# A graph network's last two stages: where three of four row scatters run, which engine adds two tables, and where a scan's data lie

## The edit

Of the four scatters of a chunk, one (`Y_EARLY`) stays in stage five; the other three are issued after all adds, while the other engines go on with stage six. For that, the scaled y1 rows stay in `xl`. In the first stage a small table `need_i` is made, which holds for each group of nodes and each of four semaphores how many scatters must have landed before that group of y1 may be loaded; SyncE reads it with `value_load`. In stage six TensorE adds the two tables with identity matmuls into PSUM, VectorE adds y1 in place of GpSimd, and there are five buffers in place of eight. The scan of stage five reads its data from a PSUM bank that ScalarE fills; TensorE transposes the rows before they are scaled, and the edge weight takes up the scale.

```diff
@@ SyncE, stage six
-            def load_f(n, k, u):
-                stored(sp, f_out[u], n, k, depth=F_DEEP)
-                sp.nop(nofuse=True)
-                for q, t in enumerate((y1_d, agg_d[0], agg_d[1])):
-                    sp.dma_start(grp[u][q][0:parts_of(n), :], group(t, n)).then_inc(f_in[u], 16)
+            for q in range(2):
+                sp.wait_ge(q3["d_add"][q], 32 * NCH)
+            def load_sums(n):
+                u = n % F_DEEP
+                if n >= F_DEEP:
+                    sp.wait_ge(f_out[u], 16 * (n // F_DEEP))
+                for q in range(2):
+                    sp.dma_start(grp[u][1 + q][0:parts_of(n), :], group(agg_d[q], n)).then_inc(f_in[u], 16)
+            def load_y(n):
+                rows_in = [sp.value_load(need_i[0:1, q * (NG + 1) + n:q * (NG + 1) + n + 1],
...
+                for q in range(4):
+                    sp.wait_ge(q3["d_y"][q], rows_in[q])
+                    sp.nop(nofuse=True)
+                u = n % F_DEEP
+                sp.dma_start(grp[u][0][0:parts_of(n), :], group(y1_d, n)).then_inc(f_yin[u], 16)
+            slots(NG + 1, [(load_sums, 0), (load_y, 1)])
@@ buffers of stage six
-        F_DEEP = 8
-        stats = [psum[:, u, 0:8 * NPP] for u in range(F_DEEP)]
+        F_DEEP = 5
+        grp = [[carve(NPP * F), carve(NPP * G), carve(NPP * G)] for _ in range(F_DEEP)]
+        stats = [carve(8 * NPP) for _ in range(F_DEEP)]
+        f_psum = [psum[:, 2 * q:2 * q + 2, :].rearrange("p b (k f) -> p (b k) f", f=F) for q in range(4)]
@@ GpSimd, stage five and six
             for n in range(NCH + Z_LATE):
                 m = n - Z_LATE
...
-                for j in (0, 2):
-                    if m >= 0:
-                        add(m, j)
-                        add(m, j + 1)
-                    if n < NCH:
-                        scatter(n, j)
-                        scatter(n, j + 1)
+                    add(m, 0)
+                    add(m, 1)
+                if n < NCH:
+                    gp.wait_ge(q3["y_ready"], 3 * n + 3)
+                    for j in range(Y_EARLY):
+                        scatter(at_chunk(3, n), j, q3["d_y"][at_chunk(3, n) % 4])
+                if m >= 0:
+                    add(m, 2)
+                    add(m, 3)
+            gp.nop(nofuse=True).then_inc(phase_done, 1)
+            for chunk in range(NCH):
+                gp.wait_ge(q3["d_y"][chunk % 4], 16 * Y_EARLY * uses(chunk % 4) + 16 * (TPC - Y_EARLY) * (chunk // 4))
+                for j in range(Y_EARLY, TPC):
+                    scatter(chunk, j, q3["d_y"][chunk % 4])
...
-            stepped(gp, [(residual_f, 2), (sum_f, 0)], NG + 1, F_DEEP)
@@ ScalarE and VectorE, stage five
+            def fill3(n, k, u):
+                act.wait_ge(q3["d_in"][u], 48 * k + 48)
+                freed(act, q3["scan"], n, depth=1)
+                act.nop(nofuse=True)
+                act.activation(p_s3[0:F, :], pl[u][0:F, :], ACT.Copy).then_inc(q3["fill"], 1)
-                scan(3, fs[w], fs[1 - w], pl[u], sn[u], n, q3["scan"])
+                scan(3, fs[w], fs[1 - w], p_s3, sn[u], n, q3["scan"])
...
-                v.tensor_tensor(byf(yy[u]), byf(yy[u]), spread(st3[w][:, 3 * TPC:4 * TPC], F), ALU.mult).then_inc(q3["y_ready"], 1)
+                v.tensor_tensor(wf3[u], st3[w][:, 3 * TPC:4 * TPC], cols(ew, 3, n), ALU.mult).then_inc(q3["y_ready"], 1)
+                v.tensor_tensor(xl_at(3, n), byf(yy[u]), spread(st3[w][:, 3 * TPC:4 * TPC], F), ALU.mult).then_inc(q3["y_ready"], 1)
@@ TensorE, stage six
+            def sum_f(n):
+                u, m = n % F_DEEP, parts_of(n)
+                pe.wait_ge(f_in[u], 32 * (n // F_DEEP) + 32)
+                if n >= 4:
+                    pe.wait_ge(f_y, 2 * (n - 4) + 2)
+                for h in range(2):
+                    at = h * (NPP // 2)
+                    for q in range(2):
+                        last = nc.tensor.matmul(f_psum[n % 4][0:m, at:at + NPP // 2, :], ident[0:m, 0:m],
+                                                byf(grp[u][1 + q], G)[0:m, at:at + NPP // 2, 0:F], start=q == 0, stop=q == 1)
+                last.then_inc(f_sum, 1)
@@ VectorE, stage six
+            def mean_f(n):
+                u, m = n % F_DEEP, parts_of(n)
+                mean = stats[u][0:m, 6 * NPP:7 * NPP].unsqueeze(2)
+                ve.wait_ge(f_in[u], 32 * (n // F_DEEP) + 32)
+                v.tensor_tensor(mean, byf(grp[u][1], G)[0:m, :, F:G], byf(grp[u][2], G)[0:m, :, F:G], ALU.add).then_inc(f_mean, 1)
...
+            def residual_f(n):
+                u, m = n % F_DEEP, parts_of(n)
+                av = f_psum[n % 4][0:m]
+                ve.wait_ge(f_yin[u], 16 * (n // F_DEEP) + 16)
+                ve.wait_ge(f_unit, 3 * n + 3)
+                v.tensor_tensor(av, av, byf(grp[u][0])[0:m], ALU.add).then_inc(f_h, 1)
...
-            stepped(ve, [(unit_f, 1), (scale_f, 3), (variance_f, 2), (norm_f, 0)], NG + 1, F_DEEP)
+            slots(NG + 1, [(unit_f, 1), (residual_f, 1), (scale_f, 3), (variance_f, 2), (mean_f, 0), (norm_f, 0)])
```

More of the change, by code:

```diff
@@ L57 @@
 Z_LATE = 3
+Y_EARLY = 1
 DUMMY = N + 1
@@ L160, in build @@
         eps_ln = sb("eps_ln", [P, 1])
+        need_i = sb("need_i", [1, 4 * (NG + 1)], I32)
         zero = sb("zero", [P, 1])
@@ L180, in build @@
         a_gm, a_sum, a_inv = psum[:, 7, 0:NPP * 16], psum[:, 7, 256:256 + NPP], psum[:, 7, 256 + NPP:256 + 2 * NPP]
+        p_b3, p_s3 = psum[:, 6, :], psum[:, 7, :]
         gm = [psum[:, 7, 288 + q * TPC * 16:288 + (q + 1) * TPC * 16] for q in range(2)]
@@ L214, in build @@
         zero_row = carve(HI)
+        n_slot = carve(4).bitcast(I32)
+        n_slotf = carve(4)
+        n_first = carve(NG + 1)
+        n_firstd = carve(1)[0:NCH, :]
         place[0] = 0
@@ L245, in build @@
         add_i = [carve(TPC).bitcast(I32) for _ in range(4)]
+        wf3 = [carve(TPC) for _ in range(4)]
         place[0] = before_p3
         a_h, a_c, a_s, a_st = (carve(width) for width in (NPP * F, NPP * F, NPP * F, NPP * 2))
-        F_DEEP = 8
[L256 to L259, removed]
-        stats = [psum[:, u, 0:8 * NPP] for u in range(F_DEEP)]
+        F_DEEP = 5
+        place[0] = 0
+        grp = [[carve(NPP * F), carve(NPP * G), carve(NPP * G)] for _ in range(F_DEEP)]
+        stats = [carve(8 * NPP) for _ in range(F_DEEP)]
+        f_psum = [psum[:, 2 * q:2 * q + 2, :].rearrange("p b (k f) -> p (b k) f", f=F) for q in range(4)]
         def fx3(u):
@@ L360, in build, with slots @@
         q12[1].update(sems("q1", "fb_ready ts_ready", "", ""))
-        q3 = sems("q3", "scan gb_ready gmax sub sq var std y_ready yt_ready yts z_ready zs eq eqc "
+        q3 = sems("q3", "fill scan gb_ready gmax sub sq var std y_ready yt_ready yts z_ready zs eq eqc "
                   "add_i sum_ready ga_ready", "d_add", "d_in d_y")
-        f_in, f_out = ([sem(f"f_{t}{u}") for u in range(F_DEEP)] for t in ("in", "out"))
+        f_in, f_yin, f_out = ([sem(f"f_{t}{u}") for u in range(F_DEEP)] for t in ("in", "yin", "out"))
+        n_made, f_mean = sem("n_made"), sem("f_mean")
         f_sum, f_sq1, f_nrm, f_std1, f_unit, f_h, f_sq2, f_var, f_std2, f_y = (
             sem(f"f_{t}") for t in ("sum", "sq1", "nrm", "std1", "unit", "h", "sq2", "var", "std2", "y"))
+        def slots(total, stages):
+            for step in range(total + max(late for _, late in stages)):
+                for fn, late in stages:
+                    if 0 <= step - late < total:
+                        fn(step - late)
         block = ctx.enter_context(nc.Block())
@@ L451, in _ @@
             phase_end(sp, 5)
-            def load_f(n, k, u):
-                stored(sp, f_out[u], n, k, depth=F_DEEP)
-                sp.nop(nofuse=True)
-                for q, t in enumerate((y1_d, agg_d[0], agg_d[1])):
-                    sp.dma_start(grp[u][q][0:parts_of(n), :], group(t, n)).then_inc(f_in[u], 16)
-            stepped(sp, [(load_f, 0)], NG + 1, F_DEEP)
+            for q in range(2):
[8 more added lines that the diff above has]
+                rows_in = [sp.value_load(need_i[0:1, q * (NG + 1) + n:q * (NG + 1) + n + 1],
+                                         min_val=16 * uses(q) * Y_EARLY + 16 * (TPC - Y_EARLY),
+                                         max_val=16 * TPC * uses(q)) for q in range(4)]
+                for q in range(4):
[4 more added lines that the diff above has]
+            slots(NG + 1, [(load_sums, 0), (load_y, 1)])
             phase_end(sp, 6)
@@ L488, in _ @@
             iota(zero_row, [[0, Z_RUN], [P, Z_BLOCKS]], ZROW, 1)
+            iota(n_slot, [[-1, 4]], 4, 1)
+            iota(n_first, [[GR, NG + 1]], GR, 0)
             gp.wait_ge(c_dst, 1)
@@ L543, in add, with scatter @@
                                       ga[m % 4][:, j * G:(j + 1) * G], None, compute_op=ALU.add).then_inc(q3["d_add"][j % 2], 16)
[L545 to L548, removed]
+            def scatter(chunk, j, done):
```

(128 more changed lines are left out.)

## The program it belongs to

```python
# x (100000, 64); 50000 edges (src, dst) sorted by dst; dst = 100000 * uniform ** 2
def _edge_conv(x, src, dst, W, b, n_nodes):
    feat = jnp.concatenate([x[dst], x[src] - x[dst]], axis=-1)
    msg = jax.nn.relu(feat @ W + b)
    agg = jax.ops.segment_max(msg, dst, num_segments=n_nodes)
    return jnp.where(jnp.isfinite(agg), agg, 0.0)

def L0(x):                       # three times
    for W, b in ((W0, b0), (W1, b1), (W2, b2)):
        x = jnp.concatenate([x, _edge_conv(x, src, dst, W, b, n)], axis=-1)
    return jnp.max(x.reshape(n, 64, 4), axis=-1)

def L1(x):
    agg = jax.ops.segment_sum(edge_weight[:, None] * x[dst], src, num_segments=n)
    out = agg @ weight + bias
    return out / jnp.maximum(jnp.linalg.norm(out, axis=-1, keepdims=True), 1e-12)

y1 = _layernorm(x + L0(x))
return _layernorm(y1 + L1(y1))
```

## The kernel as it stood

| what | value |
|---|---|
| median of three runs | 3729.68 us (3728.72 to 3734.95) |
| the profiled execution's own time | 3737.34 us |
| its span | 3735.5 us |
| busy: PE, DVE, ACT, POOL | 50%, 60%, 23%, 75% of the span |
| chain that ended last, by engine | POOL 52%, issue 23%, PE 8%, DMA 7%, DVE 7% |
| chain that ended last, POOL's lines | L499 27%, L542 17%, L547 8% |
| first scatter of stage five, last add of stage five | start at 2091.36 us; end at 3409.31 us |
| 2500 to 3000 us: DVE busy, POOL busy, granted clock, DMA share | 231.55 us, 409.96 us, 0.50, 0.35 |
| 3500 to 3600 us: DVE busy, POOL busy, DMA share | 92.82 us, 77.72 us, 0.99 |
| two pieces of the chain in stage six | a load of a table 5.25 us, a store of the output 7.25 us |
| repeat of VectorE's scaling pass (L1364) in stage six | every 5.75 us |

### One profiled run, no edit

How to read it: one execution, slowest core, us unless ns; L and a number is a source line. 1 busy time by engine, 2 the same in 40 slices (tenths; PEclk the granted TensorE clock), 3 DMA queues, 4 the chain that set the end, 5 groups by cost and what they waited for, 6 DMA issues and landing times.

```text
span 3735.5 us, 45186 instructions
## 1 busy us (share of the span) xinstructions
PE 1853.9 (50%) x7096; PEld 980.7 (26%) x7096; DVE 2240.7 (60%) x4346; ACT 863.5 (23%) x1716; POOL 2810.4 (75%) x2465
## 2 busy tenths in 40 slices
PE   4980006777767777688888633333333333330000
PEld 1220002222233333332332433333333333330000
DVE  5990007777757777677778744444444444442996
ACT  0003305555533333211111111111111111111432
POOL 5777767777757777677777588888888888887775
PEclk9995558888878888866666555555555555555555
DMA  4619926666668877767777433333333333325995
GB/s 170 217 60 350 318 60 178 190 180 179 188 162 207 212 200 212 183 202 212 206 210 214 101 58 57 58 58 57 54 54 56 56 55 55 53 32 173 367 373 201
DMA packets 547303, 581.75 MB, mean 156 GB/s; under 512 B 332692, under 2 KB 351039, under 8 KB 547246
## 3 DMA queue, kind: packets, MB, share of 16 engines
q1 hardware_dynamic: 215530, 247.18, 22.0%
q10 hardware_dynamic: 212548, 260.06, 20.6%
q0 software_dynamic: 119168, 73.96, 14.1%
HBM read 336.87 MB, written 235.06 MB: 153 GB/s over the span
## 4 chain that ended last, share of the span: by engine, by line
POOL 52%; issue 23%; PE 8%; DMA 7%; DVE 7%; POOLq 1%; ACT 1%; SPq 1%; ACTq 0%; DVEq 0%
POOL work L499 27%; POOL agg L542 17%; POOL y_d L547 8%; PE psum L986 2%; PE psum L985 2%; PE psum L974 2%; DMA work<-table,first_g 2%; DMA work<-xpos,src_g 1%; DVE psum L1356 1%; DVE psum L1341 1%; PE psum L947 1%; DMA xl<-agg 1%; DMA work<-table,last_g 1%; POOLq L187 1%; DMA work<-in_x_dram 1%
## 5 line engine op out<-in xcount | busy, mean ns | idle before, releaser
L542 POOL DMA_INDIRECT agg<-work x392 | 667.0, 1702 | 119.9 <-issue 119.9
L1209 DVE TENSOR_TENSOR_SCAN work<-work,psum 64x512 f32<-64x512 f32 x485 | 606.4, 1266 | 166.9 <-PE psum L986 124.9
L947 PE MATMUL psum<-ident,work 64*128 64x64 f32 x1960 | 243.8, 265 | 781.2 <-DVE work L1209 778.1
L547 POOL DMA_INDIRECT y_d<-work,dst_s x392 | 411.9, 1051 | 149.8 <-issue 118.2
L499 POOL DMA_INDIRECT work<-in_x_dram,dst_g x392 | 382.9, 977 | 143.1 <-issue 118.9
L499 POOL DMA_INDIRECT work<-table,last_g x392 | 374.1, 954 | 139.5 <-issue 116.1
L499 POOL DMA_INDIRECT work<-xpos,src_g x392 | 374.1, 954 | 133.6 <-issue 109.7
L499 POOL DMA_INDIRECT work<-table,first_g x392 | 374.2, 955 | 133.3 <-issue 115.0
L947 PEld LDWEIGHTS psum<-ident,work 64*128 64x128 f32 x1960 | 184.1, 166 | 1101.3 <-issue 1101.3
L1313 DVE TENSOR_TENSOR work<-src_f,work 128x4 int32<-128x4 f32 x98 | 17.5, 179 | 540.3 <-DMA agg<-work 539.2
L985 PE MATMUL psum<-work,ident 128*128 128x512 f32 (+1 forms) x392 | 283.9, 815 | 29.4 <-DVE work L1209 28.7
(11 more groups left out here) (144 smaller groups left out, 3423.2 us busy)
## 6 DMA issues: line engine op xcount, KB each, us to landing
work<-same_d SPq DMA_DIRECT2D x392, 128.0 KB, 3.1
xl<-agg SPq DMA_DIRECT2D x96, 520.0 KB, 8.0
work<-in_x_dram ACTq DMA_DIRECT2D x72, 512.0 KB, 5.3
agg<-fill ACTq DMA_DIRECT2D x49, 520.0 KB
agg<-fill ACTq DMA_DIRECT2D x98, 260.0 KB
xpos<-work ACTq DMA_DIRECT2D x48, 528.0 KB, 5.0
part_d<-work ACTq DMA_DIRECT2D x98, 256.0 KB
table<-work ACTq DMA_DIRECT2D x196, 128.0 KB
```

The lines of the kernel that those rows point to most:

```text
L542: gp.indirect_dma_start(agg_d[j % 2][:, :], bass.IndirectOffsetOnAxis(ap=add_i[m % 4][:, j:j + 1], axis=0), ga[m % 4][:, j * G:(j + 1) * G ...
L547: gp.indirect_dma_start(y1_d[:, :], index(dst_s, 3, n, j), yy[u][:, j * F:(j + 1) * F], None, bounds_check=N - 1, oob_is_err=False).then_i ...
L947: last = nc.tensor.transpose(bank[:, j * F:(j + 1) * F], rows_t[0:F, j * P:(j + 1) * P], ident[0:F, 0:F])
L1209: v.tensor_tensor_scan(back(out_[0:F, :], l), back(flags[0:F, :], l), back(data[0:F, :], l), start, ALU.add, ALU.max).then_inc(done, 1)
```

## A guess before measuring

GpSimd was taken to bound the edge stage, VectorE and then five buffers the last. From 3730 us, minus 430 for the edge stage, plus 182 for the last, came 3482 us; predicted 3480 us, range 3425 to 3565.

## Measured

Faster: a run takes 3.9% less time than it did.

The changed kernel takes 3582.78 us in the median of four runs (3580.76 to 3588.04) against 3729.2 us before, a ratio of 0.9607 with a 95% interval of 0.9590 to 0.9623. It is 146 us faster; 3480 us had been forecast, with a range that ended at 3565 us. The profiled execution took 3581.06 us, its span is 3579.3 us.

A forecast was written before the change was run, and what follows sets the result against it.

The forecast's parts named there:

- A chunk would cost 8.8 us on GpSimd: Edge stage: four adds at 1.87 us plus 1.3 us, down from 13.5 us; 450 us off over 98 chunks.
- the filling of the pipeline: Edge stage: the pipeline fills with less to do on GpSimd, giving 20 us back, so 430 us are saved.
- The long adds beside the scan would go: Edge stage: adds beside the scan, 2.09 us against 1.57 us, lose that stretch with the scan's data in PSUM.
- The late scatters would cost 1.3 us each: Beside the last stage: the 294 scatters left take 1.3 us each, 382 us in all.
- queue behind the loads: Last stage, strongest way to slower: scatters at 2.6 us each end 764 us after the last add; about 3760 us; slower 0.04.
- the share sqrt(n/49): Last stage: sorted targets make each group wait for a square-root share of the scatters; group 10 released after 181 us.
- A group of the last stage would take 8 us: Last stage: five buffers must cover load, sums and store, so 8 us a group; 39 groups make 312 us.
- the 7.3 us forecast for VectorE: Last stage: VectorE also adds the residual, about 1.2 us, and two small products, from 5.75 to 7.3 us a group.
- The tail would take 15 us: End of the last stage: 15 us after the groups, within 508 us from the last add, 182 us more than before.

## Afterwards

### Why the direction was right and the time too early

**The main cause.** GpSimd's work on adds and scatters is the bound of the edge stage: before, four of each made 13.4 us for a chunk of 512 edges. The change takes three scatters of each chunk, 294 in all, out of that stage and runs them beside the last one, where GpSimd has nothing else to do. With all four scatters put back and the rest of the change left in, the kernel takes 3817 us; with three of them moved, 3583 us. The move is worth 234 us: it brings the last add forward by 341 us and makes the last stage 101 us longer. It also pays for a last stage that the rest of the change has made slower: without late scatters beside it that stage takes 430.6 us against 326.2 us before.

**A chunk would cost 8.8 us on GpSimd.** This step failed. It counted four adds and a scatter at their issue cost. An add also waits for the landing of the one before it on the same table, and this wait was put at nothing. It had been nothing: in the old order two scatters stood between one pair of adds and the next. With one scatter, the last two adds of a chunk and the first two of the next stand back to back, some 3.7 us apart on a table, while the last add of a chunk now lands 4.6 us after its start, in place of 3.2 us before. GpSimd waited 0.87 us a chunk beyond the usual 0.30 us of issue, and a chunk took 9.88 us. From the first scatter to the last add that is 974 us against 888 us forecast, 86 us more: 106 us for 98 chunks, less some 20 us that the forecast had added for the filling of the pipeline and that were not needed. The span came to 3579 us against 3487 us forecast for it (3482 us, and 5 us by which the span before lay above the 3730 us of the sum), 92 us more: these 86 us and 23 us in the last stage, less 18 us by which the first scatter came earlier. With the scatter put after the four adds instead, the kernel takes 3516 us: 67 us, most of that miss, are this order. Part of the longer landing comes from the loads that SyncE issues at that moment: with two of the three cut to 2 rows, so that the scan works on stale data, the last add lands in 4.2 us and the kernel takes 3547 us. Another 0.16 us is the add's own issue, 1.73 us in place of 1.58 us before. Where the rest comes from is not shown.

**The long adds beside the scan would go.** Right, and worth little. With the scan's data back in SBUF the kernel takes 3598 us, 15 us more, and adds of 2.0 to 2.1 us are back. The mean add is then 1.66 us, against 1.60 us with the data in PSUM and 1.72 us before the change, so about half of the shortening comes from the place of the data; the other half goes with the rest of the change. Adds of 1.8 us remain in the changed kernel beside VectorE's compares (L1356, L1358), whose operands all lie in SBUF. The Trainium skill ("SBUF — State Buffer", section "SBUF: two separate sides") says that a VectorE operation with two SBUF inputs, beside a GpSimd operation that reads SBUF, holds a port pair that the two share, for the whole instruction; the runs agree in direction, with 0.5 us added to an add beside a scan of 1.27 us.

**The late scatters would cost 1.3 us each.** Right: 0.98 us and 0.30 us of issue, 1.29 us, and the moved scatters did not queue behind the loads. The forecast also let the n-th of the 49 groups of y1 be loaded once the share sqrt(n/49) of the 382 us of late scatters had passed. That held: the sixteenth group was loaded 225 us after the last add, where 382 x sqrt(16/49) gives 218 us.

**A group of the last stage would take 8 us.** Right at 8.1 us, and for the reason given, five buffers in place of eight: with four buffers a group takes 13.6 us and the kernel 3802 us, while VectorE's passes keep their 1.23 us. That the figure came so close is partly luck: the 8 us were set a little above the 7.3 us forecast for VectorE and not added up along a loop. Two loops through the buffers have nearly the same length, 16 us for two groups: one through TensorE's sums and ScalarE's square, one through the load of y1 and SyncE's register loads ahead of it, which tell how many scatters must have landed. Taking the first apart (the store ahead of the square on ScalarE) changed nothing, 3584 us; in the chain of waits the second loop then stands in its place, at 16.3 us. A sixth buffer was not tried.

**The tail would take 15 us.** Too short. From the residual of the 47th group to the end are 51 us for two groups and the drain; at 8 us a group and 15 us of tail it would have been 31 us. A load of the last, short group took 20.6 us. The 20 us are about the whole miss of 23 us in the last stage (531.5 against 508 us).

**What offset it.** The stages ahead, which the change hardly touches, ended 14.7 us earlier. Their 1176 gathers of tables and positions took 944 ns in place of 954 ns and the 392 first ones 968 in place of 977 ns, which makes 15 us. Why a gather became 10 ns shorter is open.

### What to carry to other kernels

When work is taken off the engine that bounds a stage, look at what that work was hiding: two operations that must follow each other need their landing time between them, and the removed ones had filled it. Compare the landing with the new distance before summing issue costs, with a margin for the loads that will fall beside it, and put what is left of the filler where the distance is shortest. Before trusting one loop as the bound of a pipeline through buffers, follow the others of nearly the same length: shortening one gives nothing while another returns the same buffers as late.

### What the hardware showed that was not expected

The last group has 106 partitions in place of 128, and its load held up the end in both kernels: 31.56 us before and 20.59 us after, against medians of 8.0 and 4.7 us for a full group's load of the same tables. The DMA view of the changed kernel from 3528 to 3550 us, cut into 40 slices (busy tenths of the 16 engines, then GB/s), with the load of the group before it, which took 18.8 us:

```profile
DMA  0000112993111177961111111111111111111111
GB/s 0 15 8 30 38 45 83 410 418 128 45 38 45 60 142 246 410 239 60 53 45 61 45 61 45 61 45 61 45 61 45 53 53 53 53 53 53 52 52 45
...
work<-y_d SPq DMA_DIRECT2D x1, 512.0 KB, 18.8
```

For most of that time about a tenth of the engines was busy, at some 50 GB/s, while the last stage moved 271 to 283 GB/s in the stretch of full groups. The Trainium skill ("DMA: Bandwidth & Descriptors", section "Why a DMA increments its semaphore by 16 and not by 1") states that such a DMA uses the largest number of engines up to 16 that divides the slowest dimension of both its access patterns. With 106 partitions there that is 2, and a busy share of one tenth agrees with 2 of 16.

Indirect adds cost GpSimd 1.55 us where nothing holds them up, plain scatters 0.98 us and gathers 0.94 us, for 128 rows each, with 0.30 us between two of them.
